# Taking the next pair's first row maximum behind the first collecting pass on VectorE

## The edit

The maximum of the pair's first tile moves from ahead of the bracket to between the two collecting passes, on VectorE's own queue. The maximum of the second tile stays behind the second collecting pass. No other engine's program changes. The opening slot of each step, which has no pair to solve, calls both maxima elsewhere and isn't touched.

```diff
--- before.py
+++ after.py
@@ -1240,13 +1240,11 @@
                         last = FIXED + PROBES[step] - 1
                         dve.tensor_copy(T["tp"][:, :], tx[:, 0, :, last])
                         dve.tensor_copy(T["xp"][:, :], tx[:, 1, :, last])
-                        if begin:
-                            row_max(0)
                         together(bracket())
                         for a in range(TILES):
                             collect(a)
-                        if begin:
-                            row_max(1)
+                            if begin:
+                                row_max(a)
                         if end:
                             finish()
                         window(True)
```

## What the kernel has to compute

```python
h = jnp.maximum(_layernorm(x, axis=-1), 0.0)
S = adj + eye(n)
Rf = S / clip(S.sum(axis=1, keepdims=True), 1e-12)
Rb = S / clip(S.sum(axis=0), 1e-12)[:, None]
Xf, Xb, Xa = h, h, h
for s in range(2):
    logits = (Xa @ W1) @ W2 @ (Xa @ W3).T
    # per row: sort downwards, keep until the cumulated softmax reaches 0.9
    masked = where(keep, logits, -inf)
    A = softmax(masked, axis=1)
    Xf, Xb, Xa = Rf @ Xf, Rb @ Xb, A @ Xa
    Z = Z + (Xf @ U1[s] + Xb @ U2[s] + Xa @ U3[s])
Y = h + Z
out = x + (Y - mean(Y)) / sqrt(var(Y) + 1e-5) * gamma + beta
```

## The kernel as it stood

| | before |
|---|---|
| time, median of 3 | 2638.3 us (2637.24 to 2638.62) |
| profiled execution | 2638.33 us, span 2636.7 us |
| TensorE busy | 2122.6 us (81%) |
| VectorE busy | 2048.3 us (78%) |
| ScalarE busy | 1248.4 us (47%) |
| chain that ended last | VectorE 44%, TensorE 34%, issue 9% |
| row maximum, 52 of 3617 ns | 188.1 us busy, 68.1 us idle before |

### Its profile

One profiled execution on the slowest core, in us unless ns is written; L12 is line 12 of the kernel. 1 busy time (PEld: TensorE's weight loads), 2 busy tenths in 40 slices (PEclk: granted clock), 3 DMA queues, 4 the chain that ended last, 5 costly groups with the idle time before them and its releaser, 6 DMA issues.

```text
span 2636.7 us, 31611 instructions
## 1 busy us (share of the span) xinstructions
PE 2122.6 (81%) x8594; PEld 1496.6 (57%) x8594; DVE 2048.3 (78%) x5675; ACT 1248.4 (47%) x1710; POOL 129.0 (5%) x171
## 2 busy tenths in 40 slices
PE   2759995898999989136898999595999999999655
PEld 1547774777777777123346656263565566566244
DVE  1387888777888778851589888888898889889883
ACT  3445552554555555014345665362655655655321
POOL 1010000100000000000000000000000000000001
PEclk9989997999999999668998999797999999999877
DMA  4444441544444434003220211111112111211100
GB/s 123 119 115 88 107 111 55 120 113 90 112 107 113 104 88 98 10 2 98 87 67 22 67 57 36 53 29 45 43 42 59 56 38 51 72 36 38 38 17 21
DMA packets 94434, 181.01 MB, mean 69 GB/s; under 512 B 8832, under 2 KB 54336, under 8 KB 94272
## 3 DMA queue, kind: packets, MB, share of 16 engines
q1 hardware_dynamic: 86784, 135.07, 17.5%
q0 software_dynamic: 7488, 44.31, 8.8%
HBM read 158.89 MB, written 20.45 MB: 68 GB/s over the span
## 4 chain that ended last, share of the span: by engine, by line
DVE 44%; PE 34%; issue 9%; DVEq 5%; ACT 4%; DMA 3%; SPq 0%; ACTq 0%; POOL 0%; POOLq 0%
PE ax L464 13%; PE sg L541 9%; DVE w L1010 6%; DVE found L1014 6%; DVE e L1161 6%; DVE w L866 5%; DVE negmax L820 4%; PE tr L444 3%; DVEq L805 2%; DMA slab<-in_adjt 2%; PE lg L477 2%; PE lg L478 1%; DVE found L1024 1%; DVE e L1171 1%; PE op L513 1%
## 5 line engine op out<-in xcount | busy, mean ns | idle before, releaser
L541 PE MATMUL sg<-feat,slab 128*128 128x257 f32 (+1 forms) x2704 | 900.5, 490 | 42.5 <-DMA slab<-in_adjt 42.3
L541 PEld LDWEIGHTS sg<-feat,slab 128*128 128x128 f32 x2704 | 510.4, 190 | 418.3 <-issue 320.2
L698 ACT ACTIVATE junk<-e,minus_t 128x3327 bf16<-128x3327 f32 x144 | 442.2, 3071 | 237.1 <-DVE minus_t L859 149.1
L444 PE MATMUL tr<-ident,e 128*128 128x128 f32 x1352 | 210.5, 284 | 272.6 <-DVEq L1179 157.7
L634 ACT ACTIVATE e<-lg 128x512 f32<-128x512 f32 (+1 forms) x364 | 203.7, 565 | 449.0 <-PE lg L478 448.3
L607 ACT ACTIVATE pt<-tr 128x512 f32<-128x512 f32 (+1 forms) x442 | 238.4, 556 | 299.3 <-PE tr L444 298.9
L464 PE MATMUL ax<-xa,pt 128*128 128x256 f32 x1352 | 338.9, 394 | 45.6 <-ACT pt L607 45.6
L444 PEld LDWEIGHTS tr<-ident,e 128*128 128x128 f32 x1352 | 174.4, 147 | 320.7 <-DVEq L1179 124.5
L464 PE MATMUL ax<-feat,pt 128*128 128x256 f32 x1352 | 329.8, 386 | 6.3 <-ACT pt L607 6.3
L866 DVE SCALAR_TENSOR_TENSOR w<-e,tx 128x3327 f32<-128x3327 f32 x84 | 309.4, 3684 | 7.6 <-issue 0.6
L464 PEld LDWEIGHTS ax<-xa,pt 128*128 128x128 f32 x1352 | 254.5, 198 | 83.1 <-ACT pt L607 33.2
(11 more groups left out here) (248 smaller groups left out, 1859.2 us busy)
## 6 DMA issues: line engine op xcount, KB each, us to landing
slab<-in_adjt SPq DMA_DIRECT2D x104, 448.0 KB, 3.4
xa<-in_adjt POOLq DMA_DIRECT2D x52, 832.0 KB, 9.1
slab<-in_adjt SPq DMA_DIRECT2D x104, 384.0 KB, 3.2
part_dram<-part SPq DMA_DIRECT2D x26, 256.0 KB, 4.1
part<-part_dram SPq DMA_DIRECT2D x26, 256.0 KB, 3.0
xa<-in_x SPq DMA_DIRECT2D x1, 3328.0 KB, 15.5
qh<-q_hi SPq DMA_DIRECT2D x52, 64.0 KB, 2.7
ql<-q_lo SPq DMA_DIRECT2D x52, 64.0 KB, 2.8
```

Of the source, the lines that this page charges most:

```text
L444: last = pe.transpose(tr[i][:, b * P:(b + 1) * P], s, ident[:, :])
L541: last = pe.matmul(dst, slab[p % 2][:, b, :], rhs, start=j == 0, stop=False)
L698: act.activation(junk[:, 0:N], es[a][:, 0:N], fn, bias=minus_t[:, a:a + 1], accum_out=into[:, a:a + 1]).then_inc(probed, 1)
```

## On the chip

The kernel needs nearly the same time, 0.36% less.

The kernel takes 2628.1 us (median of 7 runs, 2626.2 to 2630.6) against 2638.3 us, a ratio of 0.9964 with a 95% interval of 0.9954 to 0.9974. On a second occasion the same kernel measured 2627.3 us against 2638.3 us, ratio 0.9962 (0.9949 to 0.9976).

The account below looks back on a forecast made before the run. TensorE's attention chain, then ScalarE's output copies and exponentials, were taken to bound plain first-step slots. 2638.3 - 1 - 2.75 = 2634.6 us, taken as 2635 since TensorE may swallow some; range 2631.5 to 2638.5 us.

Parts of the forecast that it names:

- Nearly all of the idle time at the moved maximum goes: VectorE's waits at the row maximum outside the opening stretches: nearly all 40.6 us in 12 slots should go.
- Most of it doesn't reach the end: Plain first-step slots: VectorE waits at the first guess instead, as exponentials follow ScalarE's last output copy, behind TensorE's attention chain.
- The first slot of the second step wins 2.75 us and passes it on: No attention to finish there, VectorE leads: the second maximum and second exponential come 2.75 us earlier, shortening the kernel.
- Eleven slots of the first step win 1 us together: First step: slack behind the exponentials is 0 to 0.3 us per slot, counted as 1 us won over eleven slots.
- the slack behind the exponential: First-step gap between second exponential's accumulator read and VectorE's first guess: 0 to 0.3 us per slot, 1 us counted.
- The rival that would have made the kernel slower: Twelve later second-step slots: first exponential beside second collecting pass costs about 0.5 us each, 2644 us; slower 0.05.

## Afterwards

### Why the prediction was wrong

The direction and the mechanism on VectorE were right; the size was wrong, 3.3 us where 10.2 us (2638.3 to 2628.1 us) were measured.

- *Nearly all of the idle time at the moved maximum goes.* Right: the wait there fell from 66.3 to 26.0 us, and what is left belongs to the opening slots, which the change doesn't touch.
- *Most of it doesn't reach the end, since VectorE then waits for ScalarE's output copy and exponential.* Right: the waits at the output sums and at the first guess grew by 35.1 us together. In a plain slot VectorE now waits 1.77 us for the output copy and 1.15 us for the exponential, and the slot takes what it took (70.96 us before, 71.25 us after).
- *The first slot of the second step wins 2.75 us and passes it on.* Right in the slot (76.47 to 73.66 us between the first guesses), too high for the whole: with the order changed in the second step alone the kernel took 2635.3 us against 2637.1 us, 1.8 us (interval of the ratio 0.9986 to 1.0003, which includes no change at all). In the trace with both steps changed VectorE's lead over before shrinks from 10.28 us at the end of that slot to 8.34 us at the last first guess.
- *Eleven slots of the first step win 1 us together.* This is the term that failed. With the order changed in the first step alone the kernel won 6.2 us (2630.8 against 2637.1 us). It was sized from the slack between the exponential and the first guess alone, with what VectorE, ScalarE and TensorE wait for, and left out GpSimd, whose copies run beside the moved passes.

The main cause of the measured outcome is thus the first step, 6.2 of the 8.0 us that the two halves measured apart. The only piece of it that was isolated is a collision that the old order had in one slot: GpSimd's copy of the graph product began 0.17 us behind VectorE's collecting pass, was held for its length (3.78 us instead of 0.40 us), and so issued its accumulating transfers 3.5 us late; TensorE then waited 4.04 us for a graph block instead of 0.83 us. With the second tile's copy put behind the transfers in every slot, and the maximum left where it was, the kernel took 2634.3 us instead of 2637.1 us, 2.7 us. In the new order the copy falls beside the maximum, which doesn't hold it. That one slot had the collision and others not hangs on tenths of a microsecond: in five other slots before, the same copy began 0.09 to 0.22 us ahead of the collecting pass and took 0.40 us.

A second piece is the slack behind the exponential. Summed over the eleven slots, the first guess stood 4.48 us behind the accumulator reads before and 2.41 us after, so up to 2.1 us of VectorE's lateness went; the forecast had seen it and counted half, because the next slot's row sums wait for TensorE. This was read from the traces and not isolated. With the copy put behind the transfers in both kernels, and so the collision out of both, the move of the maximum is still worth 4.0 us (2630.4 against 2634.3 us); the second step's 1.8 us and these 2.1 us would make 3.9 us. That agrees with the medians and shows no more than that: in the two traces the first step takes 890.4 us in the old order and 892.4 us in the new one, between its first and last row sums, the latter in an execution that took 4.3 us more than its median.

Open are some 2 to 4 us: the pieces, 2.7 and 4.0 us, make 6.7 us, the halves 8.0 us, the whole 10 to 11 us, with intervals of 2.5 us and more to either side of each. A candidate is VectorE's wait at its first operation (L1118) behind a loop that it skips, for which the trace names no engine. In two slots of the first step it was 5.34 and 4.92 us before, 3.60 and 5.17 us after, 4.00 and 3.61 us when after was run again. It passes on in full: in each of the eight traces the slot with the first of the two takes 69.0 to 69.6 us and this wait.

Behind the second of these waits the next slot differs too. TensorE's transposes, which need the mask that VectorE makes a few operations later, waited 3.82 us before, 3.12 us after and 2.06 us when after was run again. In four traces, among them before and after, TensorE's granted clock then stood at 0.50 (the lower level, 1.2 GHz) for 2 us or more of the slot's first 4 us, and the slot took 72.6 to 73.5 us; in the other four, among them after run again, it stayed at 1.00 and the slot took 70.7 to 70.8 us. One kernel, after, shows both, so the order of the maximum doesn't settle it. Whether the new order makes the long waits rarer isn't shown: nothing here isolates it.

The rival that would have made the kernel slower, a first exponential that costs time beside the second collecting pass, didn't come in its size: it would have cost about 0.5 us in each of these slots, some 6 us, but the eleven slots behind the first one of the second step lengthened by 1.94 us together, 0.77 us of it in one and 0.32 us or less in each of the others (92.73 and 92.90 us, 93.15 and 93.23 us in two of them).

### What to carry to other kernels

Removed idle time is worth only what stands between the engine and its next wait, so look for the rows where it will wait next, as done here. But moving a long pass by a few us also moves what runs beside it: list what every other engine does in the stretch the pass leaves and the one it enters, above all short GpSimd copies whose queue issues transfers behind them. Where one slot of a regular pipeline is some us longer than its neighbours, its rows are worth reading ahead of a forecast.

### What the runs showed of the hardware

A GpSimd copy of 128x256 that reads and writes SBUF was held for as long as a VectorE pass that reads one tile and writes another through scalar_tensor_tensor ran: 3.78 us instead of 0.40 us, and twice over at the first slot, 7.25 us for two copies beside two probes. In these rows it counts which begins first: a copy that began 0.12 us ahead of such a pass took 0.40 us (at 765.85 us before), and one that began 0.45 us ahead of the end of a pass took 0.71 us (at 366.24 us after). Beside the maximum, a TENSOR_REDUCE, it took 0.40 us, and the issue of a transfer beside a collecting pass took its usual 1.76 us. The Trainium skill, page "SBUF — State Buffer", section "SBUF: two separate sides", states that VectorE and GpSimd share one port pair under an exclusive lock, held for the whole instruction, also by a VectorE operation with two SBUF inputs against a GpSimd operation that reads SBUF. The traces agree: the collecting pass has the tile as both inputs, the maximum has one.

TensorE's wait cost more than itself. After 4.04 us without a matmul its granted clock stood at 1.00 while idle and then at 0.73 and 0.50 of full speed (the lower level is 1.2 GHz, full speed 2.4 GHz), and 26 graph matmuls took 7.59 us instead of 6.04 us. Stretches of the kernel before, then of after: start and end, us, busy time of TensorE's matmuls and weight loads, VectorE, ScalarE and GpSimd (with the number of instructions), granted clock, DMA share, GB/s.

```profile
496.50:500.50 4.00, 0.00 (x0) 0.00 (x0) 3.05 (x20) 3.17 (x3) 0.00 (x0) 1.00 0.59 173
500.50:503.00 2.50, 2.48 (x8) 2.06 (x9) 1.91 (x11) 1.62 (x1) 0.00 (x0) 0.73 0.01 6
503.00:505.00 2.00, 2.00 (x6) 1.59 (x5) 0.59 (x6) 1.97 (x3) 0.00 (x0) 0.50 0.01 4
505.00:508.00 3.00, 3.00 (x15) 2.60 (x15) 2.92 (x3) 2.97 (x3) 0.00 (x0) 0.99 0.44 131
```

```profile
499.00:502.70 3.70, 3.70 (x19) 3.00 (x18) 2.42 (x16) 2.23 (x3) 0.00 (x0) 1.00 0.38 108
```

In the kernel with the second step alone changed the same slot waited 2.30 us and its 26 matmuls took 5.90 us at a granted clock of 1.00: no such fall, which is a good part of why the slot took 74.53 us there and 77.47 us in the trace of before.
